# An audio tower block on eight cores: input loaded once and turned on TensorE, first stage reordered

## The chip, the cores and the metric

The kernel runs as one program on all 8 cores of one Trainium2 chip (two dies of four cores). Every core works alone on its own two batches. The metric is the device time in microseconds of the slowest core.

## The reference

The input x is (16, 750, 192). Only every second token is kept. Each segment of 64 kept tokens attends to itself with x as query, key and value; then come a linear attention with 12 heads of 16 channels and a small routed tree layer, each on normalised tokens and with a residual.

```python
xs = x.reshape(B, -1, SEGMENT_SIZE, D)[:, :, ::DILATION_RATE, :]
scores = jnp.einsum('bnqd,bnkd->bnqk', xs, xs) * scale
attn = jax.nn.softmax(scores, axis=-1)
out = jnp.einsum('bnqk,bnkd->bnqd', attn, xs)
...
q = jax.nn.softmax(q, axis=-1)
k = jax.nn.softmax(k, axis=-2)
kv = jnp.einsum('bhnd,bhne->bhde', k, v) / math.sqrt(D)
out = jnp.einsum('bhnd,bhde->bhne', q, kv)
...
h = _L0_tok_ref(x)
h = h + _L0_attn_ref(_layernorm(h, axis=-1), ...)
h = h + _L0_ffn_ref(_layernorm(h, axis=-1), ...)
```

## The kernel before

A core holds two batches (b = 0, 1), each of three tiles (t = 0, 1, 2) of 128 tokens, so two segments to a tile. Each engine runs one list of calls, written out by hand, in that order; engines meet through semaphores. The order of calls at the end of each engine's block is thus the schedule.

The first stage works a batch at a time. `scores` multiplies x by channel with itself; DVE takes the maxima and subtracts them, ACT takes the exponentials (`exponentials`), PE turns them (`transpose_exponentials`), ACT copies them into a block-diagonal `seg_pt` (`blocks`), and PE multiplies by x by token (`segment_values`). A column of ones at the end of `x_tok` gives the row sums in the same matmul. ACT scales the product by the reciprocal sum into `h` (`tokens`), DVE takes mean and variance, GpSimd the power -1/2, and DVE normalises into `y`. x is loaded twice for this, by channel (`x_ch`) and by token (`x_tok`).

The second stage turns `y` on PE (`transpose_tile` for batch 0, `transpose_chunk` for batch 1), splits it into a rounded part and a rest (`round_first`, `round_second`, `left_of_first`, `left_of_second`) and multiplies in five passes by weights that are split likewise (`queries_and_values`, `keys`). The 64 rows of the second weight half are loaded twice, as `w_raw[:, 1]` (the rows repeated) and as `rest_raw` (rows, bias and zeros). The router weights go through `center_router`, `transpose_router`, `copy_router` and `project_router`. After that come the linear attention and the tree layer. `keep_warm` puts filler matmuls of 512 columns into PE's list.

## Time and profile before

| | |
|---|---|
| three timed runs | 50.93 us median (50.19 to 51.47) |
| profiled execution, its own time | 49.79 us |
| span of its slowest core (core 1) | 48.2 us |
| spans of the eight cores | 47.6 to 48.2 us |
| mean granted TensorE clock by core | 0.963 to 0.999 |

The span is from the first to the last instruction of a core; 1.6 us lie around it. All rows below are of core 1 where nothing else is said, and their times count from the start of its span. A float32 matmul that isn't a transpose shows as two records.

### The profile page before, as it was taken

To read this page: it belongs to the slowest core of one execution; us is meant where nothing else is said; L and a number is where in the kernel's file an instruction comes from. 1 tells how busy PE (TensorE), PEld (TensorE's weight loads), DVE (VectorE), ACT (ScalarE), POOL (GpSimd) and SP (SyncE) were. 2 spreads that over 40 slices of the span, in tenths; PEclk is the share of its full clock that TensorE was granted. 3 is DMA by queue.
4 is the path that set the end of the run, shared out by engine and by line. 5 is a ranking of instruction groups with operands and counts; after the bars stand their busy time and mean duration, and the time that the engine had idled before them with its cause. 6 is when DMAs were issued, how large, how long until landed. Compare 5 with 4: busy or idle time off the path is not lost.

```text
span 48.2 us, 1147 instructions; the slowest of 8 cores (47.6 to 48.2 us)
## 1 busy us (share of the span) xinstructions
PE 40.4 (84%) x266; PEld 29.4 (61%) x266; DVE 32.8 (68%) x134; ACT 23.7 (49%) x67; POOL 13.5 (28%) x36
## 2 busy tenths in 40 slices
PE   0889969916969969999999999999997999879700
PEld 0314615607456737889999999999995964326200
DVE  0784182036993799999999868278949899838610
ACT  1900030096985597008989897999052014183100
POOL 1673000000978004620001600000701787750000
PEclk9999999999999999999999999999999999999955
DMA  0189499999300000000000000000000000000183
GB/s 0 43 181 186 147 270 295 316 307 254 92 9 7 0 14 7 0 0 0 0 0 0 0 0 0 0 0 14 0 0 7 0 0 0 7 0 0 67 309 113
DMA packets 2502, 3.19 MB, mean 66 GB/s; under 512 B 240, under 2 KB 1792, under 8 KB 2496
## 3 DMA queue, kind: packets, MB, share of 16 engines
q1 hardware_dynamic: 2464, 3.10, 23.5%
q0 software_dynamic: 32, 0.02, 0.5%
q8 instruction: 2, 0.03, 0.3%
q14 instruction: 4, 0.03, 0.2%
HBM read 2.53 MB, written 0.59 MB: 65 GB/s over the span
## 4 chain that ended last, share of the span: by engine, by line
PE 47%; DMA 16%; issue 9%; SPq 9%; DVE 8%; ACT 3%; DVEq 0%; ACTq 0%
DMA wp_nat<-wp_nat_dram 16%; PE psum L875 13%; PE psum L857 7%; PE psum L922 5%; PE psum L892 4%; PE psum L900 3%; PE psum L941 2%; PE psum L882 2%; PE psum L910 2%; PE psum L947 2%; PE psum L805 2%; PE psum L831 2%; PE psum L931 2%; SPq L247 2%; SPq L245 1%
## 5 line engine op out<-in xcount | busy, mean ns | idle before, releaser
L947 PE MATMUL psum<-warm 128*128 128x512 bf16 x32 | 9.7, 424 | 1.4 <-DVE warm L486 1.4
L875 PE MATMUL psum<-w_hi,yt 128*128 128x416 f32 x18 | 5.7, 369 | 0.5 <-DVE yt L557 0.5
L922 PE MATMUL psum<-mix,q_ch 97*128 97x224 f32 (+1 forms) x24 | 5.2, 356 | 0.3 <-DVE mix L599 0.3
L232 POOL TENSOR_TENSOR q_norm<-q_exp,q_rsum 128x288 f32<-128x288 f32 x2 | 1.9, 958 | 12.0 <-DVE q_rsum L580 12.0
L947 PEld LDWEIGHTS psum<-warm 128*128 128x128 bf16 x32 | 2.9, 103 | 3.8 <-issue 1.9
L922 PEld LDWEIGHTS psum<-mix,q_ch 97*128 97x128 f32 (+1 forms) x24 | 4.3, 189 | 0.6 <-issue 0.6
L311 POOL TENSOR_TENSOR rstd<-var,minus_half 128x1 f32<-128x1 f32 x6 | 3.2, 544 | 4.0 <-DVE var L538 4.0
L875 PE MATMUL psum<-w_lo,yt 128*128 128x416 f32 x12 | 4.2, 353 | 0.0
L875 PEld LDWEIGHTS psum<-w_hi,yt 128*128 128x128 f32 x18 | 3.4, 188 | 1.2 <-issue 1.2
L285 POOL TENSOR_TENSOR w_lo<-rest_raw,rest_hi 128x608 fp32r<-128x608 f32 x1 | 1.5, 1472 | 7.9 <-ACT rest_hi L356 7.9
L816 PE MATMUL psum<-x_tok,seg_pt 128*128 128x193 f32 x12 | 2.5, 333 | 1.3 <-ACT seg_pt L345 1.3
L857 PE MATMUL psum<-yt,w_hi 128*96 128x384 f32 x12 | 3.5, 344 | 0.0
L780 PEld LDWEIGHTS psum<-x_ch 96*64 96x64 f32 x48 | 2.0, 150 | 2.3 <-issue 2.3
L411 ACT ACTIVATE gelu<-h,rstd 128x32 f32<-128x32 f32 x6 | 1.7, 314 | 3.2 <-POOL rstd L316 3.1
L816 PEld LDWEIGHTS psum<-x_tok,seg_pt 128*128 128x128 f32 x12 | 2.0, 190 | 2.0 <-issue 1.8
L366 ACT ACTIVATE h<-psum,seg_rz 128x192 f32<-128x192 f32 x6 | 2.4, 417 | 1.4 <-DVE seg_rz L525 1.4
L339 ACT ACTIVATE seg_p<-seg_p 128x192 f32<-128x192 f32 x2 | 0.7, 358 | 4.5 <-DVE seg_p L520 4.5
L857 PE MATMUL psum<-yt,w_lo 128*96 128x384 f32 x8 | 2.7, 338 | 0.0
L499 DVE TENSOR_TENSOR w_lo<-w_raw,w_hi 128x608 fp32r<-128x608 f32 x1 | 0.8, 791 | 2.8 <-ACT w_hi L350 2.8
L373 ACT ACTIVATE yt<-psum 128x128 fp32r<-128x128 f32 (+1 forms) x4 | 1.3, 326 | 2.8 <-PE psum L831 2.8
L406 ACT ACTIVATE q_ch<-psum 96x384 f32<-96x384 f32 x4 | 1.8, 479 | 1.7 <-PE psum L910 1.7
L350 ACT ACTIVATE w_hi<-w_raw 128x608 fp32r<-128x608 f32 x2 | 1.4, 710 | 2.4 <-DMA w_raw<-w_qkv_dram 2.4
(101 smaller groups left out, 97.1 us busy)
## 6 DMA issues: line engine op xcount, KB each, us to landing
w_raw<-w_qkv_dram SPq DMA_DIRECT2D x2, 304.0 KB, 7.0
x_tok<-x_tok_dram SPq DMA_DIRECT2D x2, 288.0 KB, 6.9
rest_raw<-w_rest_dram SPq DMA_DIRECT2D x1, 304.0 KB, 7.2
x_ch<-x_ch_dram SPq DMA_DIRECT2D x1, 288.0 KB, 4.9
out<-result SPq DMA_DIRECT2D x1, 288.0 KB, 2.2
x_ch<-x_ch_dram SPq DMA_DIRECT2D x1, 192.0 KB, 3.2
out<-result SPq DMA_DIRECT2D x1, 192.0 KB, 2.0
wp_ext<-wp_t_dram SPq DMA_DIRECT2D x1, 168.0 KB, 7.3
```

The costliest lines, as they stand in the source:

```text
L232: return vec.tensor_tensor(by_head(q_norm[b][:, :, half_heads]), by_head(q_exp[b][:, :, half_heads]), q_rsum[b][:, :, g * GH:(g + 1) * GH] ...
L311: nc.gpsimd.tensor_tensor(rstd1[b][:, t:t + 1], var1[b][:, t:t + 1], minus_half[:, t:t + 1], ALU.pow).then_inc(rstd1_done, 1)
L366: nc.scalar.activation(h[b][:, t, :], bank(H_BANKS[b][t])[:, 0:D], ACT.Copy, scale=seg_rz[b][:, t:t + 1]).then_inc(h_copied, 1)
L406: nc.scalar.activation(q_ch[b][0:CH, g, :], q_ch_ps(b, g), ACT.Copy).then_inc(q_ch_copied, 1)
L411: nc.scalar.activation(gelu[b][:, t, :], h2[b][:, t, D:XD], ACT.Gelu, scale=rstd2[b][:, t:t + 1]).then_inc(gelu_done, 1)
L780: last = nc.tensor.matmul(s_ps(b)[half(s), t, :], segment, segment, start=(c == 0), stop=(c == 1))
L816: nc.tensor.matmul(bank(H_BANKS[b][t])[:, 0:D + 1], seg_pt[b][:, t, :], x_tok[b][:, t, :], start=True, stop=True).then_inc(h_done, 1)
L857: last = nc.tensor.matmul(k_ps(b, g), w[:, a, at:at + CH], yt[b][:, c, :], start=(i == 0), stop=(i == len(passes) - 1))
L875: last = nc.tensor.matmul(qv_ps(b, t), yt[b][:, c, t * P:(t + 1) * P], w[:, a, 0:QVR], start=(i == 0), stop=(i == len(passes) - 1))
L892: last = nc.tensor.matmul(kv_ps(b)[:, g, :], vr_tok[b][:, t, heads], k_tok[b][:, t, heads], start=(t == 0), stop=(t == NT - 1))
L922: last = nc.tensor.matmul(bank(OUT_BANKS[b][t])[:, 0:XD], q_ch[b][0:k, g, t * P:(t + 1) * P], mix[b][0:k, g, :], start=(g == 0), stop=(g = ...
L947: nc.tensor.matmul(bank(free_bank)[:, 0:wide * P].rearrange("p (r c) -> p r c", c=P), still, still.unsqueeze(1).to_broadcast([P, wide, P]) ...
```

## The change

- x is loaded only by token, in one DMA for each batch. PE turns it (`turn_input`, two transposes to a tile), and DVE and ACT copy the result to `x_ch` (`input_by_channel`).
- The maximum is scaled and passed as bias; the exponential reads the scores from PSUM and its accumulator gives the row sums `seg_z`. The column of ones is gone.
- Statistics and normalisation of the first stage read the undivided product from PSUM, with an epsilon scaled by the squared row sum; `tokens` leaves the path of `y`.
- The second weight half is loaded once, with 16 rows for the bias. GpSimd makes the second copy of the rounded rows, DVE the masked copy.
- Batch 0's maxima, exponentials, transposes and block copies go tile by tile. All four engines' lists are ordered anew, with 24 fillers in place of 32, and PSUM banks are given out anew.

```diff
-            sp.dma_start(x_ch[0][:, 0, :, :], x_ch_in[0, :, 0]).then_inc(x_ch_first_loaded, 16)
-            sp.dma_start(x_ch[0][:, 1:NT, :, :], x_ch_in[0, :, 1:NT]).then_inc(x_ch_loaded[0], 16)
-            sp.dma_start(x_ch[1][:, :, :, :], x_ch_in[1]).then_inc(x_ch_loaded[1], 16)
-            sp.dma_start(x_tok[0][:, :, 0:D], x_tok_in[0]).then_inc(x_tok_loaded[0], 16)
-            sp.dma_start(w_raw[:, 0, :], w_qkv_in[:, 0, :]).then_inc(w_a_loaded, 16)
-            sp.dma_start(rest_raw[:, :], w_rest_in).then_inc(rest_loaded, 16)
-            sp.dma_start(w_raw[:, 1, :], w_qkv_in[:, 1, :]).then_inc(w_b_loaded, 16)
-            sp.dma_start(x_tok[1][:, :, 0:D], x_tok_in[1]).then_inc(x_tok_loaded[1], 16)
+            sp.dma_start(x_tok[0][:, :, :], x_tok_in[0]).then_inc(x_tok_loaded[0], 16)
+            sp.dma_start(w_b_raw[:, :], w_b_in).then_inc(w_b_loaded, 16)
+            sp.dma_start(w_a_raw[:, :], w_a_in).then_inc(w_a_loaded, 16)
+            sp.dma_start(x_tok[1][:, :, :], x_tok_in[1]).then_inc(x_tok_loaded[1], 16)
+            sp.dma_start(w_in[:, :], w_in_leaf).then_inc(w_in_loaded, 16)
...
+            def repeat_second_weights():
+
+                pool.wait_ge(w_b_loaded, 16)
+                nc.gpsimd.tensor_copy(w_hi[B0:P, 1, :], w_b_raw[0:B0, :]).then_inc(w_high_repeated, 1)
+                pool.wait_ge(w_high_repeated, 1)
...
-            def exponentials(b):
-
-                act.wait_ge(s_shifted, b + 1)
-                nc.scalar.activation(seg_p[b][:, :, :], seg_p[b][:, :, :], ACT.Exp, scale=SCALE).then_inc(seg_exp_done, 1)
...
+            def exponentials(b, t):
+
+                act.wait_ge(s_bias_done, score_parts_before(b, 0 if b else t) + 1)
+                nc.scalar.activation(seg_p[b][:, t, :], s_ps(b, slice(t, t + 1))[:, 0, :], ACT.Exp,
+                                     bias=s_bias[b][:, t:t + 1], scale=SCALE,
+                                     accum_out=seg_z[b][:, t:t + 1]).then_inc(seg_exp_done, 1)
...
+            def keep_bias():
+
+                dve.wait_ge(w_b_loaded, 16)
+                dve.wait_ge(rows_marked, 2)
+                nc.vector.tensor_scalar(w_b_hi[:, :], w_b_raw[:, :], rounded_rows[:, 0:1], None, ALU.mult).then_inc(bias_kept, 1)
...
             def normalise(b, t):
                 dve.wait_ge(rstd1_done, NT * b + t + 1)
-                nc.vector.tensor_scalar(y[b][:, t, 0:D], h[b][:, t, :], moments1[b][:, t, 0:1], rstd1[b][:, t:t + 1],
+                nc.vector.tensor_scalar(y[b][:, t, 0:D], bank(H_BANKS[b][t])[:, 0:D], moments1[b][:, t, 0:1], rstd1[b][:, t:t + 1],
                                         ALU.subtract, ALU.mult).then_inc(y_done, 1)
...
+            def turn_input(b, part):
+
+                if part == 0:
+                    pe.wait_ge(ident_built, 1)
+                    pe.wait_ge(x_tok_loaded[b], 16)
+                if b == 1 and part == 0:
+                    pe.wait_ge(seg_exp_done, 2)
+                tiles = TURN_PARTS[b][part]
+                for t in range(tiles.start, tiles.stop):
+                    for c in range(2):
+                        last = nc.tensor.transpose(x_ps(b, tiles)[:, t - tiles.start, c, :], x_tok[b][:, t, c * CH:(c + 1) * CH], ident[:, :])
+                last.then_inc(x_turned, 1)
```

On PE, this is the list of the kernel before from the scores of batch 1 (L780) up to its first segment values (L816 on `x_tok1`); L795 and L805 are the router, L788 turns exponentials:

```order
L780 MATMUL psum<-x_ch1 64x64 x12
L795 MATMUL psum<-ident,w_in_c 96x32 x2
L947 MATMUL psum<-warm 128x512 x2
L816 MATMUL psum<-x_tok0,seg_pt0 128x193 x3
L947 MATMUL psum<-warm 128x512 x2
L788 MATMUL psum<-ident,seg_p1 64x128 x3
L805 MATMUL psum<-router,wp_nat 97x32 x2
L805 MATMUL psum<-router,wp_nat 96x32 x2
L947 MATMUL psum<-warm 128x512 x4
L816 MATMUL psum<-x_tok1,seg_pt1 128x193 x2
```

And this is PE's list in the changed kernel from the scores of batch 1 (L871) up to its segment values (L910); L916 and L917 turn `y`, L990 is `queries_and_values`, L888 and L898 are the router:

```order
L871 MATMUL psum<-x_ch1 64x64 x12
L916 MATMUL psum<-ident,y0 128x128
L917 MATMUL psum<-ident,y0 64x128
L990 MATMUL psum<-w_hi,yt0 128x416
L990 MATMUL psum<-w_lo,yt0 128x416
L990 MATMUL psum<-w_hi,yt0 128x416 x2
...
L880 MATMUL psum<-ident,seg_p1 64x128 x3
L888 MATMUL psum<-ident,w_in_c 96x32 x2
L898 MATMUL psum<-router,wp_nat 97x32 x2
L898 MATMUL psum<-router,wp_nat 96x32 x2
L910 MATMUL psum<-x_tok1,seg_pt1 128x192 x3
```

The scores, exponential transposes, router steps and segment values of batch 1 stood ahead of `queries_and_values(0, 0)`; now batch 0's first tile goes through the five passes between the scores and the rest of these, and its other two tiles come after them all.

On ACT, this is the list of the kernel before from the first exponentials (`exponentials(0)`) to the exponentials of batch 1 (L339 on `seg_p1`):

```order
L339 ACTIVATE seg_p0<-seg_p0 128x192
L350 ACTIVATE w_hi<-w_raw 128x608
L345 ACTIVATE seg_pt0<-psum 64x3x64 x2
L356 ACTIVATE rest_hi<-rest_raw,rounded_rows 128x608
L366 ACTIVATE h0<-psum,seg_rz0 128x192
L339 ACTIVATE seg_p1<-seg_p1 128x192
```

And the same stretch of ACT's list in the changed kernel, where L376 is the exponential, L385 the block copy, L395 and L390 the rounding of the weights, L371 the copy of the turned input, L413, L418 and L425 the rounding of `y`, and L406 `tokens`:

```order
L376 ACTIVATE seg_p0,seg_z0<-psum,s_bias0 128x64
L385 ACTIVATE seg_pt0<-psum 64x64 x4
L395 ACTIVATE w_hi<-w_b_raw 64x608
L390 ACTIVATE w_hi<-w_a_raw 128x608
L371 ACTIVATE x_ch1<-psum 96x256
L371 ACTIVATE x_ch1<-psum 96x512
L413 ACTIVATE yt0<-psum 128x128
L418 ACTIVATE yt0<-psum 64x128
L406 ACTIVATE h0<-psum,seg_rz0 128x192 x2
...
L376 ACTIVATE seg_p1,seg_z1<-psum,s_bias1 128x64 x3
```

The rounding of the first weights stood between batch 0's exponentials and its block copies and now stands behind them; the exponentials of batch 1 now stand behind the copies of the turned input and behind two rounded tiles of batch 0.

## Rows read from the trace of the kernel before

**Rows 1.** Page, the chain that ended last: shares of the span by engine.
```profile
PE 47%; DMA 16%; issue 9%; SPq 9%; DVE 8%; ACT 3%; DVEq 0%; ACTq 0%
```

**Rows 2.** Chain that ended last: start, duration in us, what.
```profile
1.05 0.39 SPq L240
1.50 0.41 SPq L241
...
5.73 7.86 DMA wp_nat<-wp_nat_dram
```

**Rows 3.** Timeline of PE: start, duration in us, line, operation, count.
```profile
3.46 0.70 PE L780 MATMUL psum<-x_ch 96*64 96x64 f32 x8 [0.20 <-DMA x_ch<-x_ch_dram]
...
5.06 0.73 PE L780 MATMUL psum<-x_ch 96*64 96x64 f32 x16
...
7.33 0.49 PE L788 MATMUL psum<-ident,seg_p 128*64 128x128 f32 x3 [0.56 <-ACT seg_p L339]
...
11.23 1.22 PE L816 MATMUL psum<-x_tok,seg_pt 128*128 128x193 f32 x6 [1.34 <-ACT seg_pt L345]
...
17.86 0.43 PE L875 MATMUL psum<-w_hi,yt 128*128 128x416 f32 x1 [0.47 <-DVE yt L557]
...
19.05 0.43 PE L875 MATMUL psum<-w_hi,yt 128*128 128x416 f32 x1
...
39.23 2.32 PE L947 MATMUL psum<-warm 128*128 128x512 bf16 x10
```

**Rows 4.** Timeline of PE on core 0.
```profile
5.94 1.89 PE L947 MATMUL psum<-warm 128*128 128x512 bf16 x4
7.62 0.64 PE L788 MATMUL psum<-ident,seg_p 128*64 128x128 f32 x2
```

**Rows 5.** Timeline of ACT.
```profile
6.82 0.36 ACT L339 ACTIVATE seg_p<-seg_p 128x192 f32<-128x192 f32 x1 [4.47 <-DVE seg_p L520]
9.61 0.71 ACT L350 ACTIVATE w_hi<-w_raw 128x608 fp32r<-128x608 f32 x1 [2.42 <-DMA w_raw<-w_qkv_dram]
10.22 0.65 ACT L345 ACTIVATE seg_pt<-psum 64x192 f32<-64x192 f32 x2
```

**Rows 6.** Timeline of DVE.
```profile
6.36 0.36 DVE L520 TENSOR_TENSOR seg_p<-psum,s_max 128x192 f32<-128x192 f32 x1
...
11.90 0.17 DVE L525 RECIPROCAL seg_rz<-psum 128x1 f32<-128x1 f32 x1 [0.42 <-PE psum L816]
...
13.52 0.14 DVE L538 TENSOR_SCALAR var<-moments 128x1 f32<-128x1 f32 x1
...
14.83 0.41 DVE L542 TENSOR_SCALAR y<-h,moments,rstd 128x192 f32<-128x192 f32 x1 [0.36 <-issue]
```

**Rows 7.** Page, DMA issues: count, KB each, us from issue to landing.
```profile
w_raw<-w_qkv_dram SPq DMA_DIRECT2D x2, 304.0 KB, 7.0
x_tok<-x_tok_dram SPq DMA_DIRECT2D x2, 288.0 KB, 6.9
...
x_ch<-x_ch_dram SPq DMA_DIRECT2D x1, 192.0 KB, 3.2
...
wp_nat<-wp_nat_dram SPq DMA_DIRECT2D x1, 144.8 KB, 7.9
x_ch<-x_ch_dram SPq DMA_DIRECT2D x1, 96.0 KB, 2.3
```

**Rows 8.** Groups by line: busy us, mean ns of one.
```profile
L561 DVE TENSOR_REDUCE k_neg<-psum 96x1 f32<-96x384 f32 x4 | 2.2, 542 | 0.0
L530 DVE BATCH_NORM_STATS2 stats<-h 128x6 f32<-128x192 f32 x6 | 2.1, 353 | 0.0
L285 POOL TENSOR_TENSOR w_lo<-rest_raw,rest_hi 128x608 fp32r<-128x608 f32 x1 | 1.5, 1472 | 7.9 <-ACT rest_hi L356 7.9
L389 ACT ACTIVATION_READ_ACCUMULATOR k_exp<-psum,k_neg 96x1 f32 x4 | 0.8, 193 | 0.0
L512 DVE COPY router<-psum 96x64 f32<-96x64 f32 x1 | 0.2, 209 | 0.0
```

503 lines of the change are left out of this document (290 added, 213 removed).

## The prediction

> **What bounds the kernel now.** I read the page first. PE holds 47% of the chain that ended last and DMA 16% [rows 1]. The chain in order of time says where: it runs down SP's list of issues to the ninth load, waits 7.86 us for `wp_nat` and comes out at 13.58 us in `project_router`; four fillers and the segment values of batch 1 follow [rows 2]. PE's timeline then shows two regimes. Up to 17.86 us PE's list is broken by waits (1.34 us of it ahead of the first segment values), and from there, where `queries_and_values(0, 0)` starts, it is full: apart from one wait of 0.26 us its list runs without a gap from `queries_and_values(0, 1)` at 19.05 us to the end of attention at 39.23 us, 20.2 us in all [rows 3]. The changed kernel has the same PE work in that stretch, only ordered a little differently. So the question is a narrow one: at what time does `queries_and_values(0, 1)` start?
>
> ACT's timeline shows what makes the front late for batch 0. Its exponentials end at 7.18 us, but the block copies behind them start only at 10.22 us, because ACT's list has the rounding of the first weights in between, and that waited for its DMA until 9.61 us [rows 5]. Batch 0's `y` starts at 14.83 us [rows 6].
>
> **Loads.** The list of loads shrinks from 2473 to 1479 KB, and what `wp_nat` has ahead of it from 2064 to 1094 KB (x by channel 576 KB, by token 576, three weight loads of 304 before; now 576 by token, weights of 304 and 190, router 24 [rows 7]). Before, 288 KB had landed at 4.70 us (issue at 1.50, landing 3.2 us later) and 2209 KB at 13.58 us [rows 2, 7], which is 216 KB/us. By that rate the second weights (478 KB) land at 5.6 us, the first (782 KB) at 7.0, `x_tok[1]` (1070 KB) at 8.3 and `wp_nat` (1239 KB) at 9.1. Each is wanted later than that in what follows, so the only transfer left on the path is the first one. `x_tok[0]` is 288 KB: the first 96 KB landed at 3.35 us and 288 KB at 4.70 [rows 2, 7], the latter beside data of the third load. I take 4.4 us, between 4.2 (the other 192 KB at 216 KB/us) and 4.7.
>
> **Batch 0 up to `y`, counted from that landing.** The hop from one engine to the next is 0.10 us (DVE's shift ends at 6.72, ACT's exponential starts at 6.82 [rows 5, 6]). The new pieces:
> - Turning: first matmul 0.11 us after landing, as for the scores (3.35 to 3.46). Transposes go every 0.11 us and the last takes 0.27 (three in 0.49 [rows 3]), then a hop: DVE starts at 0.6.
> - The copy of 96x256 out of PSUM lies between 0.21 us for 64 columns and 0.54 for 384 [rows 8]: 0.4, so tile 0 is there at 1.0. ACT takes tile 1 at the same time and DVE tile 2 just behind.
> - Scores of a tile: 0.15 to PE, 0.49 for its eight records (two tiles took 0.73 [rows 3]), a hop: maximum from 1.74, about 0.23. The second maximum goes ahead of the scaling, which ends at 2.34.
> - Exponential of 64 columns: under the 0.36 us of 192 columns [rows 5], and the accumulator is read in 0.19 [rows 8]: 0.4, so it ends at 2.84. The second follows at 3.24. Transposes, hop and two block copies of 64x64 (0.4; those of three tiles took 0.65 [rows 5]) give 3.75, and PE starts the segment values of tile 0 at 4.1, those of tile 1 at 4.8 and of tile 2 at 5.3.
> - From the start of segment values to DVE it is 0.67 us (11.23 to 11.90 [rows 3, 6]). Statistics 0.35, a hop, about 0.15 for the aggregate; the variance of tile 0 stands behind tile 1's statistics and ends at 5.86. From there to `y` it took 1.17 us before (13.66 to 14.83 [rows 6]), GpSimd's power included. `y(0, 0)` starts at **7.0** after landing.
>
> That is 11.4 us against 14.83, a gain of 3.4 us. Hidden in it: `keep_bias` on DVE (608 columns, under 0.8 us) lies between the last scaling at 2.8 and the row sums at 4.2; GpSimd's two operations on the second weights (the subtraction took 1.47 us [rows 8], the copy at most as long) end near 5.1, ahead of its first power at 6.0. Without that cover each would delay `y` by its own length.
>
> **From `y(0, 0)` to `queries_and_values(0, 1)`.** Before, this took 4.2 us (14.83 to 19.05), because batch 1's first stage was already almost done. Now that stage has to fit in between, and ACT's and DVE's lists carry both. Counted from the start of `y(0, 0)`: ACT rounds tile 0 at 1.05; DVE subtracts the first weights (0.8), makes `y(0, 1)`, then the rests of tile 0 until 2.14; batch 1's maxima are scaled at 2.8. Its three exponentials stand on ACT behind two `tokens` and two rounded tiles and end at 4.1. Two roundings, `tokens(0, 2)` and the two block copies bring ACT to 5.5. Beside that DVE centres the router weights until 4.05 and copies them, behind two rests of batch 0, at 5.25; PE projects them (eight records, 0.67 us) until 6.07. Only then come the three segment values of batch 1, 0.33 us each, and `queries_and_values(0, 1)` at **7.05**. One tile of queries, 1.0 us, has been moved ahead, which is what the 20.2 us already leave out. So 2.9 of the 3.4 us are given back: 4.4 + 7.0 + 7.05 = 18.5 us against 19.05, if PE is at 2.4 GHz.
>
> **PE's clock.** In the kernel before the front doesn't depend on it. On core 0 four fillers from 5.94 us take 1.89 us, and on it two exponential transposes take 0.64 us where three take 0.49 on core 1 [rows 3, 4]: core 0 is still at the level of 1.2 GHz there, and core 1 at 2.4. Yet their spans differ by 0.2 us. In the changed kernel PE's latencies stand in the chain: six turns, the scores, the transposes and the segment values of batch 0. With 0.21 us instead of 0.11 for a transpose, 0.64 for a tile of scores and 0.65 for one of segment values, the same sum gives `y(0, 0)` at 8.6, 1.6 us later: 20.1 us. The fillers before the scores are five at 0.43, which end at 3.6, and PE then waits 0.8 us for the landing. I take the middle, 19.3 us, since core 1 was up at 5.3 us and core 0 not at 8.
>
> The Trainium skill, TensorE: Matmul & The Clock Gate, section "What's actually happening", says that the default clock is the throttled one and that activity releases it. The rows agree that PE starts at the lower level, and by that rule fewer fillers and a wait early on would lead to the 20.1 us rather than the 18.5.
>
> **The rest.** `transpose_chunk(0)` needs batch 1's `y`. Batch 1's statistics start 0.7 us after its segment values and take about as long as PE has work ahead of the chunk (two tiles of queries and one of keys, 3.0 us): I add 0.2 us, with 0 and 0.8 as bounds. The extra product for `std1` is 0.15 us twice on DVE, where DVE waits for PE anyway. In the tail the gelus of batch 1 go ahead of batch 0's coefficients, and the last `leaves` still wait for batch 1's: nothing, within 0.3 us either way.
>
> **Sum.** 19.3 - 19.05 + 0.2 = +0.45 us on a span of 48.2, so 48.65 us, and with the 1.6 us around it 50.2 us for a profiled execution that took 49.79 before. The median of the timed runs was 50.93, 1.14 above that. Of the two regimes only the front, with its eight loads ahead of `wp_nat`, has a reason to vary that much from run to run, and a late load now costs only through the first transfer. I count half of the 1.14 us as coming back: 50.93 + 0.45 - 0.6 = **50.8** us.
>
> **Rivals.**
> - The first stage wins more (chance 0.36). PE is up early on all cores, `x_tok[0]` lands at 4.2 us and 0.35 us of batch 1's chain overlap: `queries_and_values(0, 1)` at 17.9 us, no wait at the chunk. That is 1.15 us off the span, and with the loads' part (0.6 to 1.1) 48.7 to 49.2 us. For it: the cover of DVE and ACT in the middle stretch is a matter of single operations, and 1 us of those I have put in line may overlap. Against it: the copy of the router, the projection and the segment values stand in a fixed order on PE.
> - The clock decides against it (0.23). On the slowest core PE stays at 1.2 GHz through batch 0's stage and batch 1's turns: 20.1 us, the queue of ACT and DVE adds another 0.5, and with the 0.8 us at the chunk the span grows by 2.3: with no gain from the loads 53.2 us, with the half 52.6; with the clock up in the middle stretch about 52. It decides from about 1.2 us of delay on. For it: core 0's rows. Against it: a late clock also makes PE busier.
> - The loads don't get shorter in time (inside the others): the first 96 KB took 2.3 us, and if `x_tok[0]` came at 4.7 us this is 0.3 us more.
>
> The forecast, a change within 2%, has 0.41. A measurement of this kernel can tell about 2% from no change. The range that leaves out 2 in 10 goes from 48.8 us, into the first rival, to 52.2 us, into the second; within 2% is 49.9 to 51.9 us. Faster by over 2% 0.36, within 2% 0.41, slower 0.23.
>
> **What the profile after would show.** Right: block copies of batch 0 on ACT near 8 us, `y(0, 0)` near 12, PE with a wait of over 1 us between `queries_and_values(0, 0)` and `project_router`, `queries_and_values(0, 1)` at about 19.3 us, a full PE from there, and no load in the chain past the first. Wrong: `queries_and_values(0, 1)` more than 0.8 us away from that; a wait within the full stretch of over 0.5 us (then the new order, not the front, decides); or a tail that is longer or shorter by more than 0.3 us.

## The result and the profile after

The changed kernel takes 53.69 us in the median of 4 runs (53.43 to 53.75), the kernel before, beside it, 51.2 (50.19 to 51.96): a ratio of 1.059 with a 95% interval of 1.044 to 1.074. It is slower, and above the predicted range. In some executions of a kernel the cores of one die, or of both, run longer at a lower clock, and the whole takes some per cent more; where a small difference matters, the text names the executions without that, and calls them undisturbed.

| | before | after |
|---|---|---|
| profiled execution, own time | 49.79 us | 53.43 us |
| span of the slowest core, all cores | 48.2, 47.6 to 48.2 | 51.9, 50.2 to 51.9 |
| `y(0, 0)`, all cores | 14.2 to 15.0 | 12.3 to 13.7 |
| `queries_and_values(0, 1)` | 18.4 to 19.1 | 19.3 to 20.8 |
| from there to the end of attention ("the stretch") | 20.35 on each | 21.70 on seven, 21.91 on core 2 |
| from there to the end of the span ("the tail") | 8.7 to 9.1 | 9.1 to 9.5 |

On the slowest cores of the two profiled executions (core 1 before, core 2 after) the 3.7 us of span (48.2 to 51.9) are 1.79 (`queries_and_values(0, 1)` at 20.84 instead of 19.05), 1.56 (stretch) and 0.35 (tail).

The page of after, whose core is core 2: the granted clock in tenths, a slice for each 1.3 us; the shares of the chain, answering to [rows 1]; and two of the loads, answering to [rows 7].

```profile
PEclk9999999999999985589999999999999999999975
...
PE 60%; DVE 12%; issue 10%; DMA 7%; ACT 5%; DVEq 1%; ACTq 0%
...
x_tok<-x_tok_dram SPq DMA_DIRECT2D x2, 288.0 KB, 5.1
...
wp_nat<-wp_nat_dram SPq DMA_DIRECT2D x1, 144.8 KB, 6.2
```

DMA has gone from 16% of the chain to 7%, all of it the first load: that part of the change does what it says. DVE has gone from 8 to 12%. The clock fell in the slices from 18.2 to 23.4 us. The first row below is of core 2, the second of core 1 (windows: stretch, its length, busy us of PE, PEld, DVE, ACT and POOL, granted clock, DMA):

```profile
18.00:21.00 3.00, 2.62 (x15) 2.65 (x15) 2.27 (x9) 2.25 (x9) 0.00 (x0) 0.68 0.00 0
...
18.00:21.00 3.00, 2.53 (x20) 2.55 (x20) 2.74 (x13) 2.24 (x9) 0.00 (x0) 1.00 0.00 0
```

Timeline of PE of after, core 1 (start, duration, line, operation, count), answering to [rows 3]:

```profile
4.81 1.49 PE L859 MATMUL psum<-ident,x_tok 128*96 128x128 f32 x6 [1.11 <-DMA x_tok<-x_tok_dram]
6.23 1.60 PE L871 MATMUL psum<-x_ch 96*64 96x64 f32 x24
...
13.62 0.30 PE L916 MATMUL psum<-ident,y 128*128 128x128 f32 x1 [0.94 <-DVE y L607]
...
17.31 0.49 PE L880 MATMUL psum<-ident,seg_p 128*64 128x128 f32 x3 [0.40 <-ACT seg_p L376]
17.73 0.28 PE L888 MATMUL psum<-ident,w_in_c 32*96 32x32 f32 x2
18.47 0.84 PE L898 MATMUL psum<-router,wp_nat 96*97 96x32 f32 x8 [0.47 <-DVE router L565]
19.15 1.22 PE L910 MATMUL psum<-x_tok,seg_pt 128*128 128x192 f32 x6
20.07 0.48 PE L990 MATMUL psum<-w_hi,yt 128*128 128x416 f32 x1
...
22.10 0.34 PE L958 MATMUL psum<-yt,w_hi 128*96 128x384 f32 x1
...
23.49 0.88 PE L927 MATMUL psum<-ident,y 128*128 128x128 f32 x6 [0.36 <-DVE y L607]
...
25.44 0.38 PE L958 MATMUL psum<-yt,w_hi 128*96 128x384 f32 x1
26.02 0.39 PE L958 MATMUL psum<-yt,w_hi 128*96 128x384 f32 x1 [0.20 <-DVE yt L622]
```

The six turns (L859) take 1.49 us here and the 24 records of scores 1.60, on all eight cores, where later six such turns take 0.82 and 24 such records 0.97. From these lengths I take it that the front runs at the lower level; the granted clock of the profile reads 1.00 there as well. Batch 1's segment values (L910) start at 19.15 us, where in the kernel before they started at 15.40. In the stretch, which was full in [rows 3] but for one wait near its end, PE waits at two new places: `transpose_chunk(0)` (L927) for batch 1's `y`, and the third pass of `keys(1, 0)` (L958) for the rest of that `y`. Between 19.1 and 23.5 us the chain isn't on PE but on DVE, `y(1, 1)` and `y(1, 2)` last. Chain of core 1, start and duration:

```profile
20.43 0.14 DVE moments L598
...
21.72 0.06 DVE var L603
...
21.83 0.37 DVE y L607
...
22.90 0.48 DVE y L607
...
23.49 0.88 PE psum L927 x6
```

Below, times "in the stretch" count from the start of `queries_and_values(0, 1)`. The chunk starts at 2.07 us in it before, at 3.42 after. (The prediction gave the stretch of before as 20.2 us, up to the start of the fillers behind it; to the end of attention's last record it is 20.35.)

### The profile page after: what moved, and what is told of

Read it like the earlier page. It is cut to its first block, busy times and chain, and to the rows that moved or that the text cites. A ratio compares the mean times of both kernels' runs of the same rounds, so it can differ in the third digit from the quotient of the medians.

```text
span 51.9 us, 1231 instructions; the slowest of 8 cores (50.2 to 51.9 us)
## 1 busy us (share of the span) xinstructions
PE 43.6 (84%) x270; PEld 32.6 (63%) x270; DVE 36.1 (70%) x139; ACT 26.4 (51%) x83; POOL 13.5 (26%) x36
## 4 chain that ended last, share of the span: by engine, by line
PE 60%; DVE 12%; issue 10%; DMA 7%; ACT 5%; DVEq 1%; ACTq 0%
PE psum L990 10%; PE psum L1037 7%; DMA x_tok<-x_tok_dram 7%; PE psum L958 6%; PE psum L871 5%; PE psum L910 4%; PE psum L1007 4%; PE psum L1056 3%; PE psum L1015 3%; PE psum L1025 3%; PE psum L859 3%; ACT seg_p L376 3%; PE psum L1062 2%; PE psum L997 2%; PE psum L1046 2%
## 5 line engine op out<-in xcount | busy, mean ns | idle before, releaser
L1062 PE MATMUL psum<-warm 128*128 128x512 bf16 x24 | 8.0, 450 | 1.4 <-DVE warm L534 1.4
L990 PE MATMUL psum<-w_hi,yt 128*128 128x416 f32 x18 | 6.4, 413 | 0.0
L339 POOL TENSOR_TENSOR rstd<-var,minus_half 128x1 f32<-128x1 f32 x6 | 3.2, 542 | 9.7 <-DVE var L603 9.6
L990 PE MATMUL psum<-w_lo,yt 128*128 128x416 f32 (+1 forms) x12 | 4.5, 375 | 0.0
L910 PE MATMUL psum<-x_tok,seg_pt 128*128 128x192 f32 x12 | 3.9, 454 | 0.4 <-ACT seg_pt L385 0.3
L990 PEld LDWEIGHTS psum<-w_hi,yt 128*128 128x128 f32 x18 | 3.8, 214 | 0.2
L958 PE MATMUL psum<-yt,w_hi 128*96 128x384 f32 x12 | 3.7, 352 | 0.2 <-DVE yt L622 0.2
L406 ACT ACTIVATE h<-psum,seg_rz 128x192 f32<-128x192 f32 x6 | 2.4, 416 | 2.1 <-DVE y L607 2.1
L910 PEld LDWEIGHTS psum<-x_tok,seg_pt 128*128 128x128 f32 x12 | 2.6, 256 | 1.3 <-issue 1.3
L371 ACT ACTIVATE x_ch<-psum 96x256 f32<-96x256 f32 (+1 forms) x3 | 1.3, 450 | 3.5 <-PE psum L859 3.4
L859 PE MATMUL psum<-ident,x_tok 128*96 128x128 f32 x12 | 2.3, 347 | 0.9 <-DMA x_tok<-x_tok_dram 0.9
L607 DVE TENSOR_SCALAR y<-psum,moments,rstd 128x192 f32<-128x192 f32 x6 | 2.8, 474 | 0.3 <-POOL rstd L339 0.3
L859 PEld LDWEIGHTS psum<-ident,x_tok 128*96 128x96 f32 x12 | 1.7, 159 | 2.0 <-issue 1.8
L626 DVE TENSOR_REDUCE k_neg<-psum 96x1 f32<-96x384 f32 x4 | 2.2, 550 | 1.0 <-PE psum L958 0.8
L581 DVE COPY x_ch<-psum 96x256 f32<-96x256 f32 x2 | 0.8, 420 | 2.8 <-PE psum L859 2.8
L344 POOL TENSOR_TENSOR rstd<-var,minus_half 128x2 f32<-128x2 f32 (+1 forms) x4 | 2.5, 644 | 0.7 <-DVE var L696 0.5
```

Of the source, the lines that this page charges most:

```text
L339: nc.gpsimd.tensor_tensor(rstd1[b][:, t:t + 1], var1[b][:, t:t + 1], minus_half[:, t:t + 1], ALU.pow).then_inc(rstd1_done, 1)
L344: nc.gpsimd.tensor_tensor(rstd2[b][:, tiles], var2[b][:, tiles], minus_half[:, tiles], ALU.pow).then_inc(rstd2_done, 1)
L406: nc.scalar.activation(h[b][:, t, :], bank(H_BANKS[b][t])[:, 0:D], ACT.Copy, scale=seg_rz[b][:, t:t + 1]).then_inc(h_copied, 1)
L607: nc.vector.tensor_scalar(y[b][:, t, 0:D], bank(H_BANKS[b][t])[:, 0:D], moments1[b][:, t, 0:1], rstd1[b][:, t:t + 1], ALU.subtract, ALU.mu ...
L626: nc.vector.tensor_reduce(k_neg[b][:, g:g + 1], k_ps(b, g), AX.X, ALU.max, negate=True).then_inc(k_neg_done, 1)
L859: last = nc.tensor.transpose(x_ps(b, tiles)[:, t - tiles.start, c, :], x_tok[b][:, t, c * CH:(c + 1) * CH], ident[:, :])
```

## The experiments

**Parts of the changed kernel.** The first four ran once each, with the kernel before at 51.98 us beside them.

```diff
-            gelus(1, 0)
-            gelus(1, 1)
             coefficients(0, 0)
+            gelus(1, 0)
+            gelus(1, 1)
```


> The changed kernel with one line of ACT's list moved: the copy of batch 0's turned coefficients stands ahead of batch 1's gelus again. From the end of attention to the end of the span the changed kernel takes 9.1 to 9.5 us on its cores where the kernel before takes 8.7 to 9.1. Theory A (ACT's order holds up the leaves): 0.3 to 0.4 us shorter, as before. Rival (DVE's new order or the extra product does it): unchanged within 0.1 us.

53.28 us. From the end of attention to the last result it was 6.70 us on most cores, 6.85 in the changed kernel: about half of what was expected, and in the time below what one run can tell.

```diff
-            keep_warm(FILLER_BANK, 5)
+            keep_warm(FILLER_BANK, 7)
...
+            keep_warm(H_BANKS[1][0], 2)
             project_router()
```
(and 2 for 1 behind the first transposes, 5 for 2 behind batch 1's turns)

> The changed kernel with 8 more fillers on PE: 7 for 5 before the turns, 2 for 1 behind the second exponential transpose, 5 for 2 behind batch 1's turns, 2 in the wait ahead of the router's projection. If PE's lower clock is what makes the front late, it comes up earlier and the first y starts 0.5 to 1.4 us sooner after the landing, and no core falls back before the segment values of batch 1. If ACT and DVE hold the chain, the first y starts as before or later by the fillers' own length (0.2 to 0.4 us each at the lower clock), and only the fall of the clock near 19 us on core 2 goes away.

53.07 us; seven of the spans are 50.2 to 50.6 us, core 6 has 51.5. Timeline of PE, core 1:

```profile
4.82 0.90 PE L859 MATMUL psum<-ident,x_tok 128*96 128x128 f32 x6 [0.27 <-DMA x_tok<-x_tok_dram]
5.96 0.94 PE L871 MATMUL psum<-x_ch 96*64 96x64 f32 x24 [0.24 <-DVE x_ch L581]
```

On core 1, with two fillers more ahead of the turns, PE is at the upper level when the load lands, and from the first turn to `y(0, 0)` it is 7.3 us instead of 8.2. On cores 0 and 2 it comes up during the turns (1.21 and 1.14 us); on the other five the six turns still take 1.49 us. In the median of the cores it is 7.8 us from the first turn to `y(0, 0)` (8.2 without the fillers), which starts at 12.1 to 12.6 us on seven cores; the median of the spans is 50.55 instead of 51.1. So these fillers give back about 0.5 us, and the clock of the front costs up to 0.9. No core fell back before the segment values of batch 1. The stretch stays 21.70.

```diff
-            transpose_router()
-            project_router()
             segment_values(1, 0)
             segment_values(1, 1)
             segment_values(1, 2)
+            transpose_router()
+            project_router()
```


> The changed kernel with the router's transposes and projection moved on PE behind the three segment values of batch 1, and on DVE and ACT behind batch 0's last parts. Theory B (batch 1's y is late, and the router stands in its chain): segment values of batch 1 start 0.3 to 0.7 us sooner than the 18.4 to 19.8 us of the changed kernel, the waits at the chunk and at the keys of batch 1 shrink, attention ends 0.3 to 0.9 us sooner. Rival (the block copies of batch 1 on ACT are as late): less than 0.2 us.

56.31 us (and calls moved on DVE and ACT too). Counted from `y(0, 0)`, segment values of batch 1 came 0.45 us earlier, behind a wait of 0.91 us for ACT's block copies; the router's steps, with their wait of 0.47, then stand alone behind them, and `queries_and_values(0, 1)` starts 1.2 us later than before the edit. The stretch was 21.4 us on cores with the clock up, 0.3 shorter, as theory B has it; on cores 0 and 3 the clock fell behind these waits and it was 23.8 and 22.3.

```diff
-            keys(0, 0)
             transpose_chunk(0)
             transpose_chunk(1)
+            keys(0, 0)
```


> The changed kernel with the first keys of batch 0 behind batch 1's chunk on PE, as in the kernel before. From the start of the second query tile to the end of attention the changed kernel takes 21.7 us on every core, the one before 20.35. Theory B (batch 1's y comes too late for any order): PE waits about 0.9 us more ahead of the chunk and 0.55 less at batch 1's keys, so 22.0 to 22.1 us. Rival (the order of keys and chunk is what costs): 20.8 to 21.2 us.

54.76 us, stretch 23.05: 1 us more than theory B had. DVE's timeline, core 1, shows what I had overlooked:

```profile
23.06 0.47 DVE L607 TENSOR_SCALAR y<-psum,moments,rstd 128x192 f32<-128x192 f32 x1
25.52 0.55 DVE L626 TENSOR_REDUCE k_neg<-psum 96x1 f32<-96x384 f32 x1 [1.99 <-PE psum L958]
25.99 0.34 DVE L630 TENSOR_REDUCE q_max<-psum 128x12 f32<-128x192 f32 x1
26.26 0.54 DVE L617 TENSOR_TENSOR yt<-psum,yt 128x384 fp32r<-128x384 f32 x1
```

In DVE's list `key_maxima(0, 0)` (L626) stands ahead of the subtractions of batch 1's `y` (L617), so it held them until `keys(0, 0)` was through. The run said nothing on the theories.

The next pulls batch 1's scores, exponentials and segment values forward in all lists:

```diff
             turn_input(1, 1)
-            keep_warm(FILLER_BANK, 2)
+            keep_warm(FILLER_BANK, 1)
+            scores(1, 0)
+            scores(1, 1)
+            scores(1, 2)
             transpose_tile(0)
```


> The changed kernel with batch 1's first stage pulled forward in every list: its scores go ahead of the first transposes of y on PE, its maxima right behind the subtraction of the first weights on DVE, its exponentials ahead of the second tile's roundings on ACT, and its segment values ahead of the projection of the router; the bank of the third of them is another, so that it needn't wait for batch 0's last tile. Theory B (the 1.35 us that the stretch from queries_and_values(0, 1) to the end of attention is longer come from batch 1's y, which is made too late for the passes in front of it to cover): segment values of batch 1 start about 1.2 us earlier, the stretch returns to 20.3 to 20.6 us (21.7 now), and the start of queries_and_values(0, 1) moves by -0.5 to +0.3: 52.0 to 52.7 us against 53.7. Rival (the stretch is longer for its own order of key transposes and the waits on DVE): it stays at 21.4 to 21.7 and the time within 0.5 of 53.7.

53.57 us against 51.04, stretch 22.02. The theory missed, and the rival has the time but not the stretch: batch 1's segment values came about 0.7 us earlier counted from `y(0, 0)`, but `queries_and_values(0, 0)` 0.6 later, and the chunk now waited for ACT's `tokens(1, 1)`, which stands behind `values(0, 0)`, which waits for DVE. Moving one step by hand had laid its wait on the next engine.

**Parts of the change put into the kernel before.** Same chip and runs of before (51.04 us, 50.03 to 51.33) for these three.

```diff
+            sp.dma_start(wp_nat[:, :, :], wp_nat_in).then_inc(wp_nat_loaded, 16)
             sp.dma_start(w_raw[:, 1, :], w_qkv_in[:, 1, :]).then_inc(w_b_loaded, 16)
...
-            keep_warm(COEF_BANKS[0], 4)
+            keep_warm(COEF_BANKS[0], 1)
```


> The kernel before with the load of wp_nat issued two places earlier, ahead of the second weight half and of x_tok[1], and one filler in place of four behind the router's projection. Theory F (the front of the kernel before is bound by wp_nat and by four fillers of 0.85 us behind it): the projection starts at 11.8 to 12.5 us instead of 13.2 to 13.9, segment values of batch 1 at 14.2 to 14.6 instead of 14.7 to 15.4, queries_and_values(0, 1) 0.3 to 0.7 earlier: 50.2 to 50.6 us against 51.0. Rival (batch 0's y, at 14.2 to 15.0, sets queries_and_values anyway): no change, within 0.2.

50.82 us (49.6 to 51.25). In the profile `queries_and_values(0, 1)` is at 17.6 to 18.9 us, where it was at 18.4 to 19.1 before: 0.4 us earlier in the median of the cores, as theory F had it. The undisturbed executions, 49.6 and 49.87 us against the single 50.03 of before, agree with that, but are too few to show it.

```diff
+            sp.dma_start(x_tok[1][:, :, 0:D], x_tok_in[1]).then_inc(x_tok_loaded[1], 16)
...
+            keep_warm(ROUTER_BANK, 7)
+            turn_input(0, 0)
+            turn_input(0, 1)
+            turn_input(0, 2)
             scores(0, 0)
...
             input_by_channel(1)
             blocks(0)
+            round_weights(0)
```


> The kernel before, with its own order of stages and its own statistics, but with x loaded by token alone and turned on PE; seven fillers ahead of the turns, one behind the projection, and ACT makes batch 0's blocks ahead of the rounding of weights. Theory (the loads and the turning are good by themselves, the changed order of batch 1 spoils them): segment values of batch 0 at 9.3 to 9.9 us instead of 10.6 to 11.4, those of batch 1 at 12.5 to 14, queries_and_values(0, 1) at 17.0 to 18.0 instead of 18.35 to 19.07, the stretch to the end of attention unchanged at 20.35: 49.3 to 50.2 us. Rival (turning is what costs: PE's latencies at 1.2 GHz and the copies take back what the loads give): queries_and_values(0, 1) at 18.3 or later and no gain.

**49.46 us** (49.19 to 50.38, 4 runs) against 51.04. The medians differ by 3%, the undisturbed executions by less: 49.19, 49.4 and 49.53 us against the single 50.03 of before, and spans of 47.0 to 47.6 us against 47.6 to 48.2. No kernel of the study is faster. Its stretch is 20.06 us, without the 0.26 us that PE waited before, but the first result comes 4.38 us after it instead of 4.13 (core 1): from `queries_and_values(0, 1)` to the first result it is 24.4 us in both, which points to DVE, not PE, for that end. Timeline of PE, core 1:

```profile
13.92 0.89 PE L835 MATMUL psum<-x_tok,seg_pt 128*128 128x193 f32 x4 [0.28 <-issue]
...
16.59 0.43 PE L894 MATMUL psum<-w_hi,yt 128*128 128x416 f32 x1 [0.43 <-DVE yt L567]
...
17.77 0.43 PE L894 MATMUL psum<-w_hi,yt 128*128 128x416 f32 x1
```

Batch 1's segment values are at 13.9 us, ahead of `queries_and_values(0, 0)`, and the tile behind it follows at once, at 17.8. Over the cores `queries_and_values(0, 1)` starts 0.7 us earlier than before (medians 18.0 and 18.7). So loading and turning don't spoil the kernel, and this bundle gains. What of the gain is theirs is not shown: the same run also moves ACT's block copies ahead of the rounding of the weights, which the prediction had found to make the front late, moves the load of `x_tok[1]`, and drops fillers in the way that went with 0.4 us in `e6_load`. No run has these without the turning.

```diff
-            sp.dma_start(rest_raw[:, :], w_rest_in).then_inc(rest_loaded, 16)
-            sp.dma_start(w_raw[:, 1, :], w_qkv_in[:, 1, :]).then_inc(w_b_loaded, 16)
+            sp.dma_start(w_b_raw[:, :], w_b_in).then_inc(w_b_loaded, 16)
...
             first_weights_low()
+            keep_bias()
```


> The kernel before with one part of the change alone: the second weight half is loaded once with 16 rows of bias, GpSimd copies the rounded rows, DVE makes the masked copy. 300 KB less are loaded, so wp_nat lands about 1.3 us earlier by the 216 KB/us of the rows. Theory (before is bound by that load in its front): the projection starts about 1 us earlier, but four fillers and batch 0's y cover a part: 0.2 to 0.6 us faster. Rival (GpSimd's two operations and DVE's one come ahead of batch 0's first statistics and delay y): y(0, 0) 0.3 to 0.8 later, no gain or 0.5 slower.

51.22 us (50.4 to 52.6) against 51.04: no gain. On the six cores whose span stayed under 49 us `y(0, 0)` starts at 14.8 to 15.8 us, about 0.5 later than before; the projection isn't earlier (13.4 to 14.3 us, before 13.2 to 13.9). The rival was right. The two parts together (before 51.23 beside them):

```diff
+            turn_input(0, 0)
...
+            sp.dma_start(w_b_raw[:, :], w_b_in).then_inc(w_b_loaded, 16)
...
             first_weights_low()
+            keep_bias()
```

> The kernel before with two parts of the change: x by token alone and turned on PE, and the second weight half loaded once (GpSimd copies the rounded rows, DVE makes the masked copy), in its own order and with its own statistics. The first part alone took 49.5 us. Theory (loads are no longer on the path once x is turned, so the second part can only add work on DVE and GpSimd ahead of batch 0's statistics): 49.5 to 50.2 us, y(0, 0) 0 to 0.6 later. Rival (wp_nat still counts, and comes earlier): the router's projection 0.3 us earlier or more, 49.0 to 49.4.

50.91 us, ratio 0.986 (0.976 to 0.997), with `y(0, 0)` at 14.5 to 15.1 on five cores where `e7_turn` had 13.8 to 14.4. On the other three, where the scores still take 1.60 us, the length of the lower level, it is at 16.5 to 17.6. So the bundle with the turning helps and the single load of the second weights takes a part back.

**All operations of the changed kernel in the order of the kernel before.** Three tries; the last has batch 1's turns in banks 3 and 7.

```diff
+            scores(1, 0)
+            scores(1, 1)
+            scores(1, 2)
+            project_router()
+            transpose_exponentials(1, 0)
+            transpose_tile(0)
+            segment_values(1, 0)
...
             queries_and_values(0, 0)
```


> The changed kernel with every one of its operations, its loads and its second half as they are, but its front in the order of the kernel before: batch 1's turns, scores, exponentials and segment values go ahead of queries_and_values(0, 0) again, the router too, and the fillers are 7, 2, 2 and 2. Theory B (the order costs, not the operations: batch 1's y is made behind queries_and_values(0, 0), so that queries_and_values(0, 1) and then transpose_chunk(0) wait for it): segment values of batch 1 at 13.5 to 14.5 us, queries_and_values(0, 1) at 16.8 to 18.0 us (19.3 to 20.8 now), the stretch from there to the end of attention 20.0 to 20.5 us (21.7), the tail unchanged at 9.1 to 9.5: 49.0 to 50.3 us. Rival (the new operations are the cost: scaling of the epsilon, accumulator reads, statistics from PSUM, the masked copy on DVE): the stretch stays above 21 us, 51.5 us or more.

The second try is this with the tail order of `e10_tail2`, below:

> Both edits at once: the changed kernel's operations and loads with the order of the kernel before in the front and in the tail. If theories B and T both hold, 0.2 to 0.4 us under the run with the front alone: 48.8 to 50.0 us, against 51.0 before and 49.5 for the kernel before with x turned.

The third orders the lists with more care:

> All operations of the changed kernel in the order of the kernel before, done with care this time: w_in and x_tok[1] are loaded second and third, batch 1 is turned right behind batch 0's scores into banks of its own (3 and 7), so its turns need not wait for batch 0's exponentials; its maxima stand ahead of batch 0's second statistics, its exponentials ahead of the rounding of the first weights; the tail is that of the kernel before. In the last try batch 1's scores ran at 12.7 us and its segment values at 17.7, behind y(0, 0). Theory B: scores of batch 1 at 10.0 to 10.5, y(0, 0) at 12.5 to 13.5, segment values of batch 1 at 13.3 to 14.5, queries_and_values(0, 1) at 16.2 to 17.8, the stretch 20.0 to 20.6: 48.5 to 50.3 us. Rival (the operations of the changed kernel fill DVE and ACT so far that no order gives the first stage back): segment values of batch 1 at 15.5 or later, the stretch above 21, 51 us or more.

56.56, 56.54 and 55.14 us (before 51.2, 51.2 and 51.23). All three theories miss, and the stretch and the times are those of the rivals of `e9_front` and `e13_front3` (above 21 us, 51 us or more). In `e13_front3` the front is no later than before: `queries_and_values(0, 1)` at 18.0 to 18.9 us. But the stretch is 23.8 us or more: on core 4 `y(0, 0)` (at 14.2) has to share DVE with the rest of both batches, batch 1's statistics start at 17.6, and the chunk waits 1.94 us for ACT's `tokens(1, 1)`, behind `values(0, 0)`. These runs don't show that no order gives the first stage back; they show that mine did not. So what the new operations cost by themselves, apart from their order, stays open. The theory had to be tested without moving batch 1.

**The tail of the kernel before** on the changed one:

```diff
-            second_statistics(0, 0)
-            first_deviations_of_means(1)
-            second_moments(0, 0)
             add_attention(0, 1)
+            second_statistics(0, 0)
+            mix_heads(1)
+            second_statistics(0, 1)
```


> The changed kernel with the tail of the kernel before on two engines: DVE's calls from add_attention(0, 0) to the last weight_leaves, and ACT's coefficients(0, 0) ahead of gelus(1, 0). Theory T (DVE sets the first result in the tail, and its order there costs): from the end of attention to the first result 4.0 to 4.15 us instead of 4.45, to the last result 6.5 instead of 6.85: 0.3 to 0.4 us faster, 53.3. Rival (the end of attention came later for the same reason as DVE's tail, so the sum of both counts): from queries_and_values(0, 1) to the last result 28.55 us as before, no gain past 0.15.

53.58 us (53.18 to 53.8; ratio to before 1.057). In the trace the stretch is 21.48 and the last result comes 6.65 us after it instead of 6.85: 0.42 in all. Of that only the 0.20 behind attention are theory T's, which had 0.3 to 0.4; the timed median shows neither.

**What the stretch is longer for.** First the chain to batch 1's `y` is taken away. The kernel leaves out batch 1's row means and variances and makes its `y` with those of batch 0, so batch 1's output is not the reference's, and only the schedule can be read from it:

```diff
-            first_statistics(1, 0)
-            first_statistics(1, 1)
-            first_moments(1, 0)
...
-                dve.wait_ge(rstd1_done, NT * b + t + 1)
+                dve.wait_ge(h_done, NT + t + 1)
```


> The changed kernel without batch 1's statistics (row mean, variance, GpSimd's power): its y is made with batch 0's mean and reciprocal deviation, so nine operations of DVE and three of GpSimd fall out of the chain from its segment values to its y, and nothing else moves. Theory B (the stretch from queries_and_values(0, 1) to the end of attention is longer because that chain, 4.2 us, is longer than the 3 us of passes in front of transpose_chunk(0)): no wait ahead of the chunk, keys(0, 0) in 0.9 us instead of 1.4, the stretch 20.3 to 20.8 us (21.7 now). Rival (PE's own order and the splitting of batch 1's y cost it): at least 21.3.

54.08 us (one run, span of core 1 52.5); stretch 21.11 to 21.15 on the other seven cores. Timeline of PE, core 4:

```profile
23.42 0.34 PE L949 MATMUL psum<-yt,w_lo 80*96 80x384 f32 x1
23.59 0.82 PE L918 MATMUL psum<-ident,y 128*128 128x128 f32 x6
...
26.06 0.39 PE L949 MATMUL psum<-yt,w_hi 128*96 128x384 f32 x1 [0.19 <-DVE yt L622]
```

The wait ahead of the chunk is gone, `keys(0, 0)` takes 0.87 us instead of 1.39, and 0.57 us are gained: about half of what theory B had, and more than the rival allowed. The wait for the rest of `y` stays. Also, the last result comes 7.19 us after attention instead of 6.85, so 0.34 of the 0.57 is given back in the tail. Next, `keys(0, 0)` behind the chunk, without the mistake of `e4_keys`; once with batch 1's statistics left out as in `e12_cover`, once with them:

```diff
             transpose_chunk(1)
+            keys(0, 0)
...
-            key_maxima(0, 0)
             left_of_second(1, 0)
+            key_maxima(0, 0)
```


> Two edits on the changed kernel: batch 1's statistics are left out as in e12_cover (its y uses batch 0's), and keys(0, 0) goes behind transpose_chunk(1) on PE, where it stood in the kernel before, with DVE's key_maxima(0, 0) behind the two subtractions of batch 1's y instead of ahead of them. Theory (the changed stretch is what is in front of the chunk plus a fixed rest: 2.07 + 18.28 us in the kernel before, 3.42 + 18.28 in the changed one, where the chunk waits for batch 1's y and keys(0, 0) fills a part of the wait but is then missing behind the chunk, where PE waits for the splitting): with y early and keys(0, 0) back, the chunk starts 2.05 us after queries_and_values(0, 1) and the stretch is 20.2 to 20.5 us. Rival (the second half of the 1.35 us comes from the changed order of key transposes further down): 20.8 to 21.2.

> The changed kernel with the second of these edits alone, statistics kept: keys(0, 0) behind the chunk, and this time DVE's key_maxima(0, 0) moved too (in e4_keys DVE waited 2 us for keys(0, 0) ahead of the subtractions). Theory: the chunk waits 1.2 us and starts at 3.4 us after queries_and_values(0, 1), nothing behind it waits any more, the stretch is 21.6 to 21.9 us, as now. Rival: 22.4 or more, as in e4_keys (23.05).

Without batch 1's statistics (53.43 us): stretch 20.85 to 20.91 on the six cores with the clock up, no wait shown up to the transposes of keys; 0.25 us less than `e12_cover`. This is the rival's number. With the statistics (53.88 us): chunk at 3.46 after a wait of 1.27, stretch 22.18, between both. What stays in `e15_cover_keys` over the 20.35 of before is 0.5 us behind the keys: from `transpose_keys(1, 1)` to the next call it is 0.55 us where three such tiles take 0.25 before, and batch 1's `keys_by_values` takes 1.18 instead of 1.01. Timelines of DVE and PE, core 0 of `e15_cover_keys`:

```profile
31.66 0.35 DVE L658 TENSOR_TENSOR kv<-psum,head_mask 96x192 f32<-96x192 f32 x1 [0.20 <-PE psum L998]
...
33.73 0.56 DVE L664 TENSOR_TENSOR mix<-psum,k_rsum 96x448 f32<-96x448 f32 x1
...
31.71 0.41 PE L988 MATMUL psum<-ident,k_exp 96*128 96x96 f32 x3
32.26 0.51 PE L1016 MATMUL psum<-ident,q_norm 128*96 128x128 f32 x3
...
34.54 1.76 PE L1028 MATMUL psum<-mix,q_ch 97*128 97x224 f32 x8
```

By the code the transposes of queries (L1016) wait for DVE's masked `kv` and attention (L1028) for DVE's `mix`. Each starts 0.25 us behind the end of that operation (32.01 and 34.29), here and on the other cores. Before, nine transposes stood between `keys_by_values` and the first call that needs the masked `kv`, where six stand now, and `mix` stood in DVE's list ahead of the query sums, not behind them as now. This reading accounts for 0.3 and 0.17 of the 0.5 us; no run tests it.

So the 1.35 us are 0.57 (PE waits for batch 1's `y`), 0.25 (it waits for that `y`'s rest, with one call of keys less behind the chunk to cover it) and 0.5 (the new order further down, located by the trace and not tested). The three are in the order in which the runs took them away: with the statistics kept, the second edit alone makes the stretch longer (22.18).

**A better kernel?** `e7_turn` with batch 0's statistics pulled forward:

```diff
             score_maxima(1)
-            first_weights_low()
-            segment_sums(0, 0)
             shift_scores(1)
+            segment_sums(0, 0)
...
             normalise(0, 1)
+            first_weights_low()
...
             first_deviations(0, 2)
+            second_weights_low()
```


> The kernel before with x by token alone and turned on PE (e7_turn, 49.5 us), with batch 0's statistics pulled forward: DVE subtracts the first weights behind the second y instead of ahead of batch 0's sums and shifts batch 1's scores at once, ACT takes batch 1's exponentials and batch 0's tokens ahead of the masked rounding, GpSimd the powers ahead of the second weights' rest, two fillers fewer. From the trace of e7_turn DVE's 0.79 us and ACT's 0.79 us fall out of the chain to y(0, 0), ACT's list behind it is full: y(0, 0) 0.5 to 1.2 us earlier, queries_and_values(0, 1) 0.2 to 0.6 earlier: 48.9 to 49.4 us. Rival (ACT's rounding of weights now comes between y and its split): no gain, within 0.2 of 49.5.

51.8 us against 50.58, ratio 1.026 (1.017 to 1.035): slower, and outside both expectations. Timeline of DVE, core 2, and of GpSimd:

```profile
14.80 0.38 DVE L552 TENSOR_SCALAR y<-h,moments,rstd 128x192 f32<-128x192 f32 x1 [0.20 <-POOL rstd L311]
15.09 0.78 DVE L505 TENSOR_TENSOR w_lo<-w_raw,w_hi 128x608 fp32r<-128x608 f32 x1
15.80 0.16 DVE L535 RECIPROCAL seg_rz<-psum 128x1 f32<-128x1 f32 x1
15.87 1.44 DVE L552 TENSOR_SCALAR y<-h,moments,rstd 128x192 f32<-128x192 f32 x1
```

```profile
15.18 2.02 POOL L285 TENSOR_TENSOR w_lo<-rest_raw,rest_hi 128x608 fp32r<-128x608 f32 x1
```

The third `y` takes 1.44 us instead of 0.38, on all eight cores, and ends just after GpSimd's subtraction. With that elsewhere:

```diff
             round_weights(0)
+            round_rest()
             exponentials(1)
...
+            second_weights_low()
             first_deviations(0, 0)
```

> e17_turn2 with GpSimd's subtraction of the second weights ahead of its powers again, and ACT's masked rounding, which it needs, ahead of the exponentials of batch 1, as in e7_turn; DVE's order stays that of e17_turn2, with the first weights' rest behind the second y. In e17_turn2 the third y (128x192) took 1.44 us on all eight cores where it takes 0.38 elsewhere, just while GpSimd's subtraction ran, which took 2.02 us instead of 1.47. Theory (DVE and GpSimd hold each other up in that pair of operations): with the subtraction elsewhere the third y takes 0.38 us again, queries_and_values(0, 1) starts at 17.4 to 18.2 us instead of 18.6 to 19.6: 49.2 to 49.8 us. Rival (the third y waits for something else in DVE's new order): it stays above 1 us and the time at 51 or more.

Timeline of DVE, core 2:

```profile
16.02 0.36 DVE L552 TENSOR_SCALAR y<-h,moments,rstd 128x192 f32<-128x192 f32 x1
```

The third `y` takes 0.36 us again, and `queries_and_values(0, 1)` starts at 18.1 to 18.6 on six cores. 50.59 us (49.4 to 50.96, 13 runs) against 50.78, ratio 0.985 (0.976 to 0.994). The mechanism is as the theory had it, the time and the start not quite: three undisturbed executions took 49.4 to 49.56 us, where 49.2 to 49.8 was expected, but the start was to be 17.4 to 18.2. As a kernel it isn't better than `e7_turn`.

## Why the prediction was wrong

- **Loads: right in the chain; the run-to-run part is open.** `x_tok[0]` landed at 4.7 us on core 1 (turns at 4.81) and near 4.5 on core 2, at 4.0 to 4.8 over the cores; 4.2 to 4.7 had been given. No later load is in the chain. The changed kernel's median is 0.26 us above its profiled execution, where it was 1.14 before, so more came back than the half I took. That the loads are the reason isn't shown: `e14_both`, with the same short list, ran from 49.94 to 52.46 us, and what its late cores have in common is scores at the lower level.
- **Landing to `y(0, 0)`: the cold sum.** 8.3 us on core 1 (4.70 to 13.00) and 8.4 on core 2, against 7.0 at the upper level and 8.6 at the lower. I took the middle, 7.8. On core 1 of `e2_fillers`, at the upper level from the landing on, it is 7.4: so 0.9 us of it is the clock, and 0.4 a sum that was too short. By the Trainium skill, TensorE: Matmul & The Clock Gate, section "What's actually happening", activity releases the clock; more fillers did that here on core 1 in time for the turns, on the others later.
- **From `y(0, 0)` to `queries_and_values(0, 1)`: right at the upper level.** 7.05 us predicted, 7.07 on core 1. On core 2, the slowest, 7.93, as the clock fell at 19 us, behind waits of 0.39 and 0.47 us (core 1 had the same waits and kept its clock): its six segment values took 2.23 us there, 1.22 on core 1. Neither the forecast nor a rival had a fall of the clock there. The start at 19.3 to 20.8 us is up to 0.7 past the 20.1 of the cold sum.
- **The stretch: the step that failed.** "I add 0.2 us, with 0 and 0.8 as bounds": 1.35 us on seven cores. Right was what I named, batch 1's `y` against the work ahead of the chunk. Mis-sized was the chain. I set the cover at 3.0 us, and it is 2.03 + 0.87 = 2.9. I set the chain, from batch 1's first statistics on, at about the same, and it runs 3.5 us to the end of `y(1, 2)` (19.83 to 23.37), since DVE's list also carries maxima and shifts of queries. And I looked no further than the chunk: its order leaves one call of keys less behind it (0.25), and the order further down costs 0.5. I had called that PE work "only ordered a little differently" and priced the order at nothing, though front and stretch had both been ordered anew.
- **The tail: missed.** "Nothing, within 0.3 us either way": 0.35 us on the slowest cores, 0.4 between the medians of the cores. DVE's and ACT's order there holds 0.2 of it in `e10_tail2`.
- **Sum.** The forecast had +0.45 on the span (0.25 + 0.2). Measured +3.7: 1.79 + 1.56 + 0.35. So the term of the start missed by 1.54 us on the slowest core, the stretch by 1.36, the tail by 0.35. The 1.54 are the clock term taken at the middle and the fall of the clock at 19 us; between the medians of the cores the start came only 1.3 us later than before (20.07 and 18.74), 0.8 past the 19.3. The rival of the clock came nearest in size (53.2 at most, with 2.3 on the span) and in sign. Part of that is luck: it had PE at the lower level through batch 1's turns, and core 2 makes them in 0.82 us, the length of the upper level, and falls only at 19 us. And it isn't the whole, as seven cores with the clock up in the stretch still have the 1.35. Its upper end was left out of the range; with the 0.5 us of order and the tail, which no case contained, even that was short.
- **What the change gives and takes.** Loading x once and turning it, with the block copies moved and fewer fillers, gains where the order of the kernel before is kept: 1 to 2% by the undisturbed executions of `e7_turn` and the ratios of its kin `e14_both` and `e18_turn3` (0.986 and 0.985). Loading the second weights once gives nothing. Batch 1's first stage behind batch 0's first passes costs more than that in the stretch (1.35 us), since too little work is left in front of each point where its `y` is wanted. What the new statistics cost by themselves isn't separated from their order.

## What to carry to other kernels

When a stage of one batch is put behind passes of the other, count the cover at every point where the later batch joins again, not only at the first, and go through the in-order lists of all engines that its chain uses: DVE's and ACT's entries ahead of it belong to the chain. Try the parts of a change that shorten loads in the old order first, one at a time. An operation moved on GpSimd can hold up one on DVE (1.44 us for 0.38 in `e17_turn2`).

## What the runs showed of the hardware

DVE and GpSimd held each other up. Besides the 1.44 us for a `y` of 0.38 in `e17_turn2` (and GpSimd's 2.02 for 1.47), in `e13_front3`, core 4, the centring of the router weights and the masked copy took

```profile
8.42 0.98 DVE L547 TENSOR_SCALAR w_b_hi<-w_b_raw,rounded_rows 80x608 fp32r<-80x608 f32 x1 [0.90 <-DMA w_b_raw<-w_b_dram]
...
10.01 1.12 DVE L561 TENSOR_SCALAR w_in_c<-w_in,w_in_mean 32x192 f32<-32x192 f32 x1
```

where they take 0.53 and 0.31 us in the changed kernel: GpSimd's copy ran from 8.38 to 9.07 and its subtraction from 9.55 to 11.02. In each case DVE's operation ends about 0.1 to 0.3 us after GpSimd's. The Trainium skill, SBUF — State Buffer, section "Who interferes with whom", says that the one pair of ports that the two engines share is an exclusive lock: between GpSimd and a DVE instruction that takes this pair too, whoever issues first has it for the whole instruction, and the other blocks. In these three cases GpSimd started first, and the ends of DVE's operations agree with that, within the 0.1 to 0.3 us. That the overlap is the cause, `e18_turn3` shows for the first of them.

The clock fell behind waits in the middle of the kernel, and not on all cores alike: with the same waits at 17 to 18 us core 2 of the changed kernel has a granted clock of 0.68 from 18 to 21 us and core 1 one of 1.00. In `e17_turn2` all eight cores have PE idle for about 1.7 us ahead of the third tile's transposes; six then show a mean clock of 0.93 and a stretch of 21.05 to 21.37 us, two 0.99 and 20.06.
